# A message-passing GNN kernel: four target ranges laid out from both ends of a chunk's places, and fewer gathered tiles that hold two ranges

**Profiler page.** The page is one execution under the profiler, slowest core; times in us unless marked ns, Lnnn a source line. Parts: engine busy times, 40 slices in busy tenths (PEclk is TensorE's granted clock), DMA queues, the critical chain, the costliest instruction groups (busy, mean ns, idle before and its releaser), DMA issues. The chain is left out here.

```text
span 5252.9 us, 80397 instructions
## 1 busy us (share of the span) xinstructions
PE 4959.5 (94%) x26501; PEld 2533.3 (48%) x26502; DVE 2587.8 (49%) x6993; ACT 861.7 (16%) x1421; POOL 3754.4 (71%) x3869
## 2 busy tenths in 40 slices
PE   5588888699999999999999999999999999999998
PEld 1344444344445455555555555555555555555554
DVE  8899993366666533433333333333343333333332
ACT  7766662000000000000000000000000000000000
POOL 3777777777777777677777677777667777757774
PEclk9799999899999999999999999999999999999999
DMA  5255555466666766666676666676666667566654
GB/s 171 67 164 165 164 164 166 115 174 173 173 173 177 207 185 173 194 175 177 180 209 176 186 176 180 174 211 179 173 189 178 175 180 216 177 182 185 189 179 124
DMA packets 1036728, 916.10 MB, mean 174 GB/s; under 512 B 507905, under 2 KB 771453, under 8 KB 1036412
## 3 DMA queue, kind: packets, MB, share of 16 engines
q1 hardware_dynamic: 482262, 661.95, 40.5%
q0 software_dynamic: 123920, 212.72, 15.6%
q10 hardware_dynamic: 430358, 39.09, 6.0%
HBM read 766.27 MB, written 147.15 MB: 174 GB/s over the span
## 5 line engine op out<-in xcount | busy, mean ns | idle before, releaser
L706 POOL DMA_INDIRECT f_ring<-fast_hrows,f_work x3175 | 3074.6, 968 | 1163.2 <-issue 952.7
L999 PE MATMUL f_ps_a<-f_ring,f_hr 128*128 128x512 fp8e4 (+1 forms) x13560 | 3019.9, 375 | 8.6 <-DMA f_ring<-fast_adj 7.1
L999 PEld LDWEIGHTS f_ps_a<-f_ring,f_hr 128*128 128x128 f16 x13560 | 1309.9, 98 | 1471.9 <-issue 139.3
L1509 DVE TENSOR_SCALAR f_ring<-f_iota_h,f_work 128x128 f16<-128x128 f16 (+1 forms) x3175 | 611.1, 281 | 990.1 <-PE f_ps_a L1011 960.5
L684 POOL DMA_INDIRECT fast_rec<-f_slots x656 | 644.3, 982 | 213.7 <-issue 199.7
L1011 PE MATMUL f_ps_a<-f_ring 128*128 128x128 f16 (+1 forms) x5726 | 539.9, 236 | 56.2 <-DMA f_ring<-fast_hrows,f_work 56.1
L1434 DVE SCALAR_TENSOR_TENSOR f_work<-f_deg,f_bias_c,f_ps_c 128x512 f32<-128x512 f32 x125 | 93.4, 747 | 1006.2 <-PE f_ps_deg L1038 1006.2
L1011 PEld LDWEIGHTS f_ps_a<-f_ring 128*128 128x128 f16 x5726 | 438.6, 98 | 254.0 <-DMA f_ring<-fast_hrows,f_work 64.6
L802 ACT ACTIVATE f_work<-f_work,f_bsum 128x512 f32<-128x512 f32 x125 | 90.3, 722 | 2201.3 <-DVE f_work L1434 2201.3
L1384 DVE TENSOR_SCALAR f_ring<-f_iota_h,f_work 128x256 f16<-128x256 f16 x1536 | 421.2, 361 | 0.0
L958 PE MATMUL f_ps_deg<-f_ring,f_sel 128*128 128x512 fp8e4 x1536 | 395.1, 380 | 0.0
(11 more groups left out here) (322 smaller groups left out, 3150.9 us busy)
## 6 DMA issues: line engine op xcount, KB each, us to landing
f_ring<-fast_adj SPq DMA_DIRECT2D x750, 640.0 KB
fast_adj<-f_ring SPq DMA_DIRECT2D x192, 512.0 KB
f_ring<-fast_hrows,f_work POOLq DMA_INDIRECT x3175
f_deg<-fast_deg SPq DMA_DIRECT2D x125, 256.0 KB
fast_hrows<-f_work ACTq DMA_DIRECT2D x400, 64.0 KB
f_hr<-fast_hrows SPq DMA_DIRECT2D x24, 640.0 KB, 6.8
fast_rec<-f_slots POOLq DMA_INDIRECT x656
fast_hrows<-f_deg SPq DMA_DIRECT2D x1, 6528.0 KB, 39.4
```

Of the source, the lines that this page charges most:

```text
L706: nc.gpsimd.indirect_dma_start(G[:, g * 2 * H:(g + 1) * 2 * H], None, hrows, bass.IndirectOffsetOnAxis(ap=idx_tab[:, col + g:col + g + 1], ...
L999: mm = pe.matmul(sumT[buf][:, 0:cols], lhsT=hr[:, t, a * H:(a + 1) * H], rhs=a_f8[:, t * CHUNK:t * CHUNK + cols], start=(t == 0 and a == 0 ...
L1509: ins = nc.vector.tensor_scalar(OH[:, g * HALF:g * HALF + w], iota_h[:, 0:w], loc[:, bass.ds(col + g, 1)], HOT, ALU.is_equal, ALU.mult)
```

**Starting point.**

| | before |
|---|---|
| median of 3 runs | 5259.39 us |
| the profiled execution | 5254.69 us, its span 5252.9 us |
| TensorE busy | 4959.5 us, 94% of the span |
| GpSimd busy | 3754.4 us, 71% |
| VectorE busy | 2587.8 us, 49% |
| ScalarE busy | 861.7 us, 16% |
| mean granted TensorE clock | 0.985 of full speed |
| gathers from the first to the last, L706 | 969.3 to 5200.5 us |

**Reference program.**

```python
h = relu(layernorm(x))
for step in range(5):                       # lax.scan in the reference
    messages = h[dst] @ W_msg.T + b_msg
    agg = segment_sum(messages, src, num_segments=12500)
    gi = agg @ W_ih.T + b_ih                # 3 x 128 columns: r, z, n
    gh = h @ W_hh.T + b_hh
    r = sigmoid(i_r + h_r); z = sigmoid(i_z + h_z)
    n = tanh(i_n + r * h_n)
    h = (1 - z) * n + z * h
return x + h
```

**Modification.**

`RANGES` becomes (0, 6), (6, 13), (12, 19), (19, 25) for classes A and C, and (0, 6), (6, 10) for B. A tile in two ranges is now tile 6, 12, 13 or 19 (before: 5, 6, 11, 12, 13, 17, 18, 19), in class B tile 6 alone (before: 5 and 6). To make the edges fit, `begin` is set from both ends of the 3328 places: window 0 begins at 0; window 1 behind window 0, at 768 or later; window 3 ends at the last place; window 2 ends where window 3 begins, at 2560 at the latest. In B window 1 ends at place 1408. The places left over lie in the middle. The sum of the counts and the tests of the ranges move from ahead of the ranks to behind `rank_part(PARTS[0], 0)`. The constants `least` and `most` go.

```diff
-    RANGES = {"A": [(0, 6), (5, 13), (11, 19), (17, 25)], "B": [(0, 6), (5, 10)], "C": [(0, 6), (5, 13), (11, 19), (17, 25)]}
+    RANGES = {"A": [(0, 6), (6, 13), (12, 19), (19, 25)], "B": [(0, 6), (6, 10)], "C": [(0, 6), (6, 13), (12, 19), (19, 25)]}
...
+    SLOTS = TC * P
+    SPAN = RANGES["C"][1][0] * P
...
-            link(nc.vector.memset(least[:], -1.0))
-            link(nc.vector.memset(most[:], float(E)))
-            spans = {"C": (0, NC), "A": (NC, NA), "B": (NCH - 1, 1)}
-            for cls, (first, chunks) in spans.items():
-                for j, (_, b) in enumerate(RANGES[cls]):
-                    at = slice(4 * first + j, 4 * (first + chunks - 1) + j + 1, 4)
-                    nc.vector.memset(most[:, at], float((b + 1) * P))
-                    if j + 1 < len(RANGES[cls]):
-                        nc.vector.memset(least[:, at], float(RANGES[cls][j + 1][0] * P))
...
-            link(nc.vector.tensor_tensor_scan(cum[:], total[:], total[:], 0.0, ALU.add, ALU.max))
-            link(nc.vector.scalar_tensor_tensor(out=small[:, 14:15], in0=cum[:, NWIN - 1:NWIN], scalar=-float(E - T2), in1=small[:, 6:7],
-                                                op0=ALU.add, op1=ALU.add))
-            nc.vector.tensor_tensor(bad[:, 8:9], small[:, 14:15], small[:, 14:15], ALU.mult)
-            link(nc.vector.tensor_tensor(begin[:], cum[:], total[:], ALU.subtract))
-            first_of = by_chunk(begin[:])[:, :, 0:1].to_broadcast([P, NCH, 4])
-            link(nc.vector.tensor_tensor(by_chunk(cum[:]), by_chunk(cum[:]), first_of, ALU.subtract))
-            link(nc.vector.tensor_tensor(begin[:], cum[:], total[:], ALU.subtract))
+            last = 4 * (NCH - 1)
+            nc.vector.tensor_scalar(nth(begin, 1), nth(total, 0), float(SPAN), None, ALU.max)
+            link(nc.vector.tensor_scalar(nth(begin, 3), nth(total, 3), -1.0, float(SLOTS), ALU.mult, ALU.add))
+            link(nc.vector.tensor_scalar(begin[:, last + 1:last + 2], total[:, last + 1:last + 2], -1.0, float(TB * P), ALU.mult, ALU.add))
+            nc.vector.memset(nth(begin, 0), 0.0)
+            link(nc.vector.scalar_tensor_tensor(out=nth(begin, 2), in0=nth(begin, 3), scalar=float(SLOTS - SPAN), in1=nth(total, 2),
+                                                op0=ALU.min, op1=ALU.subtract))
...
             rank_part(PARTS[0], 0)
-            link(nc.vector.tensor_tensor(most[:], cum[:], most[:], ALU.subtract))
-            link(nc.vector.tensor_tensor(least[:], least[:], cum[:], ALU.subtract))
-            link(nc.vector.tensor_tensor(most[:], most[:], least[:], ALU.max))
-            nc.vector.tensor_reduce(bad[:, 4:5], most[:], AX_X, ALU.max)
+            link(nc.vector.tensor_reduce(small[:, 14:15], total[:], AX_X, ALU.add))
+            link(nc.vector.scalar_tensor_tensor(out=small[:, 14:15], in0=small[:, 14:15], scalar=-float(E - T2), in1=small[:, 6:7],
+                                                op0=ALU.add, op1=ALU.add))
+            nc.vector.tensor_tensor(bad[:, 8:9], small[:, 14:15], small[:, 14:15], ALU.mult)
+            nc.vector.tensor_scalar(nth(over, 0), nth(total, 0), -float((RANGES["C"][0][1] + 1) * P), None, ALU.add)
+            nc.vector.tensor_scalar(nth(over, 1), nth(total, 3), -float(SLOTS - RANGES["C"][3][0] * P), None, ALU.add)
+            link(nc.vector.tensor_tensor(nth(ends, 1), nth(begin, 1), nth(total, 1), ALU.add))
+            nc.vector.tensor_tensor(nth(over, 2), nth(ends, 1), nth(begin, 2), ALU.subtract)
+            nc.vector.tensor_scalar(nth(ends, 2), nth(ends, 1), -float((RANGES["C"][1][1] + 1) * P), None, ALU.add)
+            link(nc.vector.tensor_scalar(nth(ends, 3), nth(begin, 2), -1.0, float(RANGES["C"][2][0] * P), ALU.mult, ALU.add))
+            link(nc.vector.tensor_tensor(nth(over, 3), nth(ends, 2), nth(ends, 3), ALU.max))
+            nc.vector.tensor_tensor(over[:, last + 2:last + 3], total[:, last:last + 1], begin[:, last + 1:last + 2], ALU.subtract)
+            link(nc.vector.tensor_scalar(over[:, last + 3:last + 4], begin[:, last + 1:last + 2], -1.0, float(SPAN), ALU.mult, ALU.add))
+            nc.vector.tensor_reduce(bad[:, 4:5], over[:], AX_X, ALU.max)
```

More of the change, by code:

```diff
@@ L84, in build_fast @@
     T2P = T2C + K2
+    SLOTS = TC * P
+    SPAN = RANGES["C"][1][0] * P
+    assert TA == TC and SLOTS - SPAN == (RANGES["C"][2][1] + 1) * P and RANGES["B"][1][0] * P == SPAN
     SET = 4
@@ L256, in build_fast @@
         total = sb("total", [P, NWIN], F32)
-        cum = sb("cum", [P, NWIN], F32)
         begin = sb("begin", [P, NWIN], F32)
         picked = sb("picked", [P, NWIN], F32)
-        least = sb("least", [P, NWIN], F32)
-        most = sb("most", [P, NWIN], F32)
+        over = sb("over", [P, NWIN], F32)
+        ends = sb("ends", [P, NWIN], F32)
         nodeq = sb("nodeq", [P, GK + 1], F32)
@@ L1280, in _, with nth @@
             link(nc.vector.tensor_copy(total[:], ps_m[:, 0:NWIN]))
-            link(nc.vector.tensor_tensor_scan(cum[:], total[:], total[:], 0.0, ALU.add, ALU.max))
-            link(nc.vector.scalar_tensor_tensor(out=small[:, 14:15], in0=cum[:, NWIN - 1:NWIN], scalar=-float(E - T2), in1=small[:, 6:7],
-                                                op0=ALU.add, op1=ALU.add))
-            nc.vector.tensor_tensor(bad[:, 8:9], small[:, 14:15], small[:, 14:15], ALU.mult)
-            link(nc.vector.tensor_tensor(begin[:], cum[:], total[:], ALU.subtract))
-            first_of = by_chunk(begin[:])[:, :, 0:1].to_broadcast([P, NCH, 4])
-            link(nc.vector.tensor_tensor(by_chunk(cum[:]), by_chunk(cum[:]), first_of, ALU.subtract))
-            link(nc.vector.tensor_tensor(begin[:], cum[:], total[:], ALU.subtract))
+            def nth(t, j):
+                return by_chunk(t[:])[:, :, j]
+            last = 4 * (NCH - 1)
[5 more added lines that the diff above has]
+                                                op0=ALU.min, op1=ALU.subtract))
             link(nc.vector.tensor_tensor(picked[:].rearrange("p (w u) -> p w u", u=2), begin[:].rearrange("p (w u) -> p w u", u=2),
```

**Effect.** The kernel now needs 1.0% less time.

In the comparison that the prediction was made for, the changed kernel takes 5207.93 us (median of 4 runs, 5204.48 to 5210.15) and the kernel before 5259.9 us (4 runs, 5258.59 to 5266.22). The ratio is 0.9898, interval 0.9881 to 0.9915: faster by 52 us, where 42.8 were forecast. In four later comparisons the kernel before stood lower, at 5253.68, 5254.74, 5254.32 and 5256.18 us (58 runs in all), while the changed kernel, run again, took 5207.33. There the ratio is 0.9910, interval 0.9897 to 0.9924, and the medians are 46.4 us apart.

What follows compares the result with a forecast made beforehand. TensorE was taken to bound steps 1 to 4, gather issue step 0 up to its 21st chunk. Savings of 41.1 + 1.4 + 0.8 - 0.5 = 42.8 us, plus a 4.7 us offset, gave 5216.6 us, range 5207 to 5230.

Steps and rivals of the forecast that it cites:

- Part 1: Steps 1 to 4: 776 wide TensorE matmuls become narrow, each saving 0.053 us, 41.1 us in all.
- Rival (a): Narrow matmuls on TensorE fall back to their weight loads' pace, 98 ns, leaving 9 us saved and 5250 us; chance 3%.
- (b): Gathers become the bound in steps 1 to 4 and all is given back, 5259 us; chance 2%.
- (d): A window's edges leave their range and the general path does all, over 10,000 us slower; chance 2%.
- (e): The change narrows nothing, so the time stays at 5259 us; chance under 1%.
- Rival (c): Longer waits at gathers and boundaries drop TensorE's clock to 1.2 GHz, costing 10 us, 5226 us; chance 8%.
- Do gathers keep up: Steps 1 to 4: 26 gathers cost 33.1 us against a 34.43 us chunk; some 40 of GpSimd's 207 us waits go.
- Part 2: Step 0: narrower matmuls save 0 in the 21 gather-bound chunks and 1.4 us behind them, bounds 0 to 10.3.
- Edits at nothing: VectorE's shorter one-hots and step 0's degree sums, and moved padding places, save 0; the gathers stay 26.
- Part 3: Setup: less arithmetic ahead of the ranks, 0.75 us for 1.56, starts the scatter 0.8 us earlier; later tests stay hidden.
- Part 4: Step boundaries: TensorE reaches reloaded rows sooner and waits, losing 0.5 us, between 0 and 1.7.
- Sum: Whole kernel: 42.8 us saved, profiled execution 5211.9 us, plus 4.7 for the median of the runs, 5216.6 us.

Runs made afterwards that it cites:

- layout_only: Changed kernel with the new places and setup, but the old matmul and one-hot widths on TensorE and VectorE: 5252.49 us, ratio 0.9997 to the kernel before.
- none_wide: Changed kernel with all 26 tiles of a chunk narrow, second-window edges on shared tiles left out of the sums: 5165.08 us, ratio 0.9833 to the kernel before.
- widths_only: Kernel before with the new ranges but old places and setup, edges beyond a narrowed range left out: 5209.56 us, ratio 0.9913 to the kernel before.
- constants_kept: Changed kernel with the old constants' memsets kept, written into the new buffers during setup: 5204.87 us, ratio 0.9908 to the kernel before.
- pe_wide: Changed kernel with the old matmul widths on TensorE alone, VectorE's one-hots staying narrow: 5252.67 us, ratio 0.9995 to the kernel before.
- hots_wide: Changed kernel with the old widths for VectorE's one-hots alone, TensorE's matmuls staying narrow: 5206.36 us, ratio 0.9906 to the kernel before.
- hots_full: Changed kernel with every VectorE one-hot 256 columns wide in all steps, TensorE reading as much as before that edit: 5207.97 us, ratio 0.9910 to the kernel before.
- after_again: The changed kernel run once more without an edit, against the kernel before: 5207.33 us, ratio 0.9910.
- steps14_only: Changed kernel with narrow tiles in steps 1 to 4 alone, step 0 keeping the old wide tiles: 5209.19 us, ratio 0.9915 to the kernel before.

**Why the prediction was right or wrong.**

**Part 1** held. Steps 1 to 4, from the last mark of step 0 to the end, take 3455.4 us as the mean of five profiles with the old widths of TensorE there and 3413.7 of seven with the change's (each within 2.7 us of its mean). That is 41.7 us, where Part 1 and the boundaries had 41.1 - 0.5. The pace behind it, 0.053 us for each 128 columns, was measured at 0.053 down to no wide matmul at all. The sets came at the 0.56, 0.45, 0.66 and 0.55 us named, the wide group at half.

**Rival (a)**, the pace of the weight loads, is out: layout_only to none_wide show no bend. Here the Trainium skill (TensorE: Matmul & The Clock Gate, section Back-to-back issue gap) had spoken against the change, with about 81 ns a matmul at 128 columns in a stream of weight-load and matmul pairs. The measurement decides: eight narrow ones of after, each with its own load, take 0.45 us, 56 ns each. **Rivals (b), (d) and (e)** did not come: GpSimd still waits 145 us, the time is far from that of the general path, and the wide group is halved. **Rival (c)** did not come in the changed kernel, whose clock is 1.00 in the whole step, but it is real: widths_only lost 1.8 us by it at one boundary. The reading behind it, that small waits between 1300 and 1668 us left the clock at 1.00, rests on a mean that hides it. TensorE alone in the kernel before, around the waits of the earlier trace rows:

```profile
1659.00:1665.00 6.00, 4.35 (x24) 0.72 0.97 228
1661.00:1663.50 2.50, 2.50 (x13) 0.50 1.12 233
```

The 4 us at half clock and the 10 us worked out from them stand on no row.

**Do gathers keep up** held, and its 40 us of GpSimd's waits that go were too few: 62 went, from 207 to 145 (51 between the second profiles of the two kernels, 205 to 155).

**Part 2 and Edits at nothing** failed, and they are the step of the mechanism that was wrong. Part 2 said 0 for the 21 gather-bound chunks and 1.4 us behind them, and Edits at nothing said that VectorE's shorter one-hots free nothing. Profiles with the old widths on both engines have 691.7 to 693.9 us from first to 546th gather (four), those of the real narrow kinds 689.2 to 691.3 (six, without constants_kept's 687.3). So about 3 us came where 0 was said. Behind the 546th gather it was about 1.9 us for 1.4. Together that is some 5 us, inside the part's own upper bound of 10.3 and above the 4 that the range allowed for step 0.

The reason given, that a faster TensorE only waits longer for the same gather, is still right by the trace: its waits for gathered tiles grow, and the last of them ends at 1663.7 us where it ended at 1667.95. What moved is the pace of the gathers themselves, 961 ns in the mean of the 546 for 968 before, and the prediction had named this as a sign of being wrong. By the profiles it goes with VectorE's width and not with TensorE's. The six profiles with wide one-hots in step 0 have 691.0 to 693.9 us, the eight with narrow ones 687.3 to 691.3. Each kernel that parts the two engines stands with its one-hots: pe_wide 688.6, hots_wide 691.0, hots_full 692.9. Of the 3 us between the two means, 1.3 lie in gathers beside one-hots alone and 1.8 in gathers beside VectorE's other work, mostly updates. Why the second share moves with the one-hots' width is not shown. Nor do the timed runs resolve it: hots_wide is 1.0 us faster than after_again, and steps14_only leaves 0.9 us for all of step 0. Each of the profiles is one execution, two of the same kernel lie up to 0.9 us apart, and the two groups touch at 691. So the 3 us are shown in the profiles, and how much of them is in the time stays open.

**Part 3** was right on the edit and on the balance, and not on the way. The arithmetic ahead of `picked` takes 0.97 us for 1.56 (timeline of VectorE, kernel after), 0.6 saved where 0.8 was forecast:

```profile
87.07 0.19 DVE L1278 TENSOR_SCALAR f_begin<-f_total 128x25 f32<-128x25 f32 x1
87.17 0.40 DVE L1279 TENSOR_SCALAR f_begin<-f_total 128x25 f32<-128x25 f32 x1
87.60 0.15 DVE L1280 TENSOR_SCALAR f_begin<-f_total 128x1 f32<-128x1 f32 x1
87.82 0.18 DVE L1282 SCALAR_TENSOR_TENSOR f_begin<-f_begin,f_total 128x25 f32<-128x25 f32 x1
...
88.04 0.27 DVE L1285 TENSOR_TENSOR f_picked<-f_begin,f_ident 128x100 f32<-128x100 f32 x1
```

A linked operation over 25 elements with a stride took 0.40 us where the price of a one-element one, 0.20, stood in the sum. The scatter's first instruction came 2.5 us earlier (114.77 us, for 117.32; 114.1 to 115.7 in the eleven profiles with the new setup, 117.1 to 117.3 in the three with the old). 0.6 us of this are the saving above. The other 2.0 are those by which `total` already comes earlier, and the sum had no term for them. But the scatter then took longer, from its first instruction to the first gather 854.0 us in the mean of the profiles with the new setup and 852.9 in those with the old (854.8 and 852.0 in this pair), so that the first gather stands at 969.1 us on average in the kernels with the new setup and at 970.1 in those with the old: 1.0 us, for 0.8 forecast. With three profiles of the old setup and a scatter of some 1 us either way, that is agreement and not proof. The tests behind the ranks were hidden as said. The wait behind them, 1.75 us in the earlier trace rows, is still there:

```profile
117.43 0.77 DVE L1347 RECIPROCAL f_lnm<-f_lnm 128x98 f32<-128x98 f32 x1 [1.21 <-ACT f_lnm L747]
```

**Part 4** can't be read from one profile. It said about 2.0 us at the first boundary:

```profile
1812.75 1.46 PE L1001 MATMUL f_ps_a<-f_ring,f_hr 128*128 128x512 fp8e4 x6 [0.29 <-DMA f_hr<-fast_hrows]
```

It is 0.29 here, for 1.58 in the earlier trace rows. Over the profiles that wait lies between 0.17 and 1.58 us with TensorE's old widths in step 1, and between 0.29 and 2.48 with narrower ones. A term of 0.42 taken from one execution was finer than this wait allows.

**Sum** failed by two terms, neither the one on which the argument rested: Part 2's 0, where the profiles show about 3 us, and the offset of 4.7 us at the end. For the profiled execution it said 5211.9 us and 5207.2 came; between the two spans (47.9 us) step 0 gave 5.9 where Part 2 had 1.4, steps 1 to 4 gave 42.3 for 40.6, and setup -0.3 for 0.8. And "The median of the runs, 5259.39, lies 4.7 above it, so 5216.6 us" added an offset that did not belong to the kernel. It came from three runs of one comparison. In the later comparisons the median lay within 1.5 us of 5254.69, and the changed kernel's own median, 5207.9, lay 0.7 above its profiled 5207.2. By the profiled level alone the same sum would have given 5212.

**Range.** Its own bounds, added up, reach lower than was written: 5259.39 less 42.7, 4, 1.6 and 6 is 5205.1 us, not 5207. The 5207.93 measured is just inside what was written. The ratio, 0.9898 of 5259.39, is 5205.7 and lies below 5207 and above 5205.1.

What each gave, in sum: 41.7 us in steps 1 to 4, 1.0 in setup and 4 to 5 by the profiles in step 0, some 47 together, against 46.4 timed (interval 40 to 54).

**What to carry to other kernels.**

Where one engine is busy all the time, price a cut in its work by the starts of its instructions in a row of the same stream, and trust the line that two or three such rows give; here it held to a shape that the trace of before did not have. Where an engine is not the bound, a cut in its work still deserves a bound of a few microseconds instead of 0, because the pace of the engine that is the bound can depend on it; here the gathers went from 968 to 961 ns. A clock of 1.00 over 368 us can hide a few microseconds at half of it, so read the clock in short stretches around the waits. And never carry the gap between a profiled execution and a median of three runs over to the new kernel as if it were a cost: it was 4.7 us here, more than any small term of the sum.

**What the hardware showed that was not expected.**

A gather issued by GpSimd takes 0.94 us by itself, and some 30 to 50 of the 546 in step 0 take more than 1.0 us beside VectorE's updates. It depends on the operation. In the 14 profiles together, 526 of these gathers overlap nothing on VectorE but float32 TENSOR_TENSORs of 512 columns from SBUF to SBUF: 247 of them take more than 1.0 us, up to 1.44, and the mean is 1.06. The 1057 that overlap only operations which read PSUM take at most 0.96. Inside wide 16-bit one-hots it took 1.06 us in the row above, and most gathers there are not touched: in hots_full 31 of 98 take more than 1.0 us.

The Trainium skill (SBUF — State Buffer, section SBUF: two separate sides) has a rule for this: a VectorE operation in a two-port mode keeps GpSimd from writing its descriptors until it ends. For the one-hots, which are TENSOR_SCALARs, the direction agrees. The size doesn't look like a full block: the one-hots of hots_full filled 116 us between 970 and 1663 us, and the gathers there grew by 2.8 us together. For the TENSOR_TENSORs it doesn't fit, since the same section says that they have no two-port mode and were not seen to stall a DMA; here they slow more gathers than the one-hots do. What it does say of a VectorE operation with two inputs in SBUF is that it contends with GpSimd's reads of SBUF; whether a gather's reading of its indices is such a read, no run here shows.

The same program has levels that differ between comparisons, of which the four later ones ran on four different chips: the kernel before gave 5259.9 us in the first and 5253.7 to 5256.2 in the four later ones, while the changed kernel's two medians are 0.6 us apart (5207.93 and 5207.33). Why is not shown.
